# Expert stage: the left rows of a block's fourth unit built ahead of the first gating

### What does this kernel compute?

```python
xn = _rmsnorm(x, norm_w)
q = (xn @ w_q.T).reshape(b, t, H, 2, DK)
sim1 = jnp.einsum('bthd,hkd->bthk', q[..., 0, :], keys[:, :, 0, :])
sim2 = jnp.einsum('bthd,hkd->bthk', q[..., 1, :], keys[:, :, 1, :])
# top 8 of each, then top 8 of the 64 sums: scores fs, experts fi (of 4096)
wd = expert_down[fi]
wu = expert_up[fi]
hidden = jax.nn.gelu(jnp.einsum('btd,bthkd->bthk', xn, wd), approximate=False)
hidden = hidden * jax.nn.relu(fs)
return jnp.einsum('bthk,bthkd->btd', hidden, wu)
```

### What was edited?

For every block but the first, the left rows of unit 3 are built directly ahead of the loop over pieces, right behind unit 2, and no longer after the gating of piece 0. The unit's other three steps move up from behind the gating of pieces 2, 4 and 6 to behind that of pieces 0, 2 and 4. No instruction is added or removed.

```diff
                     steps = {}
                     for u in range(early_units, NUN):
                         for m, step in enumerate(build(i, u, first)):
-                            steps[2 * m if not first else 4 * u - 7 + m] = step
+                            if not first and m == 0:
+                                step()
+                            else:
+                                steps[2 * m - 2 if not first else 4 * u - 7 + m] = step
                     for n in range(NP):
                         if n == 8:
                             low(i, 7, first)
```

### What did one profiled run look like?

One profiled execution on the slowest core, in us unless ns is written; L12 is line 12 of the kernel. 1 busy time (PEld: TensorE's weight loads), 2 busy tenths in 40 slices (PEclk: granted clock), 3 DMA queues, 4 the chain that ended last, 5 costly groups with the idle time before them and its releaser, 6 DMA issues. The chain is left out here.

```text
span 1800.4 us, 45937 instructions
## 1 busy us (share of the span) xinstructions
PE 1676.4 (93%) x16962; PEld 1411.2 (78%) x16962; DVE 1449.3 (80%) x4582; ACT 869.6 (48%) x2190; POOL 125.9 (7%) x240
## 2 busy tenths in 40 slices
PE   6899999999999999999946699999999999999999
PEld 5677777777777777777745588889888888898888
DVE  5487877887877787877885888888898888888896
ACT  2755556655556655556616244444444434444442
POOL 1000000000000000000009000000000000000000
PEclk9999999999999999999968799999999999999999
DMA  5011110011110011100500000000000000000000
GB/s 191 11 33 40 37 39 25 18 37 39 37 37 18 28 37 39 37 32 19 220 27 11 7 24 17 14 14 22 22 22 22 22 20 18 11 16 22 22 22 12
DMA packets 47253, 60.41 MB, mean 34 GB/s; under 512 B 5744, under 2 KB 38512, under 8 KB 46704
## 3 DMA queue, kind: packets, MB, share of 16 engines
q1 hardware_dynamic: 47216, 59.92, 10.2%
HBM read 43.98 MB, written 15.93 MB: 33 GB/s over the span
## 5 line engine op out<-in xcount | busy, mean ns | idle before, releaser
L1388 ACT ACTIVATE tok_h<-early 128x512 f16<-128x512 f32 x256 | 161.3, 630 | 307.2 <-DVE early L1512 306.8
L301 PE MATMUL ups<-upw_h,tok_l 128*128 128x256 f16 x1024 | 280.5, 274 | 20.9 <-DVE tok_l L1520 20.9
L302 PE MATMUL ups<-upw_l,tok_h 128*128 128x256 f16 x1024 | 280.2, 274 | 0.0
L303 PE MATMUL ups<-upw_h,tok_h 128*128 128x256 f16 x1024 | 280.2, 274 | 0.0
L302 PE MATMUL dps<-zb,wd_h 128*128 128x256 f16 x1024 | 279.1, 273 | 0.0
L301 PE MATMUL dps<-zb,wd_l 128*128 128x256 f16 x1024 | 279.1, 273 | 0.0
L303 PE MATMUL dps<-zb,wd_h 128*128 128x256 f16 x1024 | 279.1, 273 | 0.0
L1377 ACT ACTIVATE early<-dps,undo_d 128x512 f32<-128x512 f32 x256 | 176.0, 687 | 179.8 <-PE dps L303 178.4
L1512 DVE SCALAR_TENSOR_TENSOR early<-cps,g_s,early 128x512 f32<-128x512 f32 x256 | 189.5, 746 | 82.0 <-ACT early L1377 50.6
L532 ACT ACTIVATE prob<-sim,negmax 128x144 f32<-128x144 f32 x512 | 188.7, 391 | 38.4 <-DVE negmax L841 38.4
L1520 DVE TENSOR_TENSOR tok_l<-early,tok_h 128x512 f16<-128x512 f32 x256 | 174.6, 682 | 3.6
(11 more groups left out here) (216 smaller groups left out, 3742.1 us busy)
## 6 DMA issues: line engine op xcount, KB each, us to landing
xin<-in_L_attn_x SPq DMA_DIRECT2D x17, 256.0 KB, 3.6
z_scratch<-zhl SPq DMA_DIRECT2D x16, 256.0 KB, 2.0
share<-in_L_ffn_expert_down SPq DMA_DIRECT2D x16, 256.0 KB, 2.8
share<-in_L_ffn_expert_up SPq DMA_DIRECT2D x16, 256.0 KB, 3.0
xres<-in_L_attn_x SPq DMA_DIRECT2D x16, 256.0 KB, 2.7
out<-y SPq DMA_DIRECT2D x32, 128.0 KB, 1.7
early<-in_L_ffn_expert_down SPq DMA_DIRECT2D x1, 4096.0 KB, 12.5
rows<-in_L_ffn_expert_up SPq DMA_DIRECT2D x1, 4096.0 KB, 22.9
```

Source lines behind the costliest of these rows:

```text
L301: pe.matmul(outp, wl, xh, start=first, stop=False)
L302: pe.matmul(outp, wh, xl, start=False, stop=False)
L303: return pe.matmul(outp, wh, xh, start=False, stop=last)
L1388: act.activation(tok_piece(tok_h, n), tok_piece(g, n), ACT.Copy).then_inc(tok_hi, 1)
```

### What were the times without the change?

| | |
|---|---|
| median of 3 runs | 1801.17 us (1800.94 to 1801.49) |
| profiled execution | 1802.19 us, span 1800.4 us |
| PE busy | 1676.4 us, 93% |
| VectorE (DVE) busy | 1449.3 us, 80% |
| ScalarE (ACT) busy | 869.6 us, 48% |
| GpSimd (POOL) busy | 125.9 us, 7% |
| mean granted clock | 0.981 |

### Did it help?

Run time went down by 1.1%.

The changed kernel takes 1780.07 us, the median of five runs (1779.96 to 1781.85), against 1800.96 us for the kernel before in as many runs beside it (1800.09 to 1801.49): a ratio of 0.9886, 95% interval 0.9873 to 0.9900. The profiled execution has a span of 1780.1 us, 20.3 us less than before.

A forecast was written before the change was run, and what follows sets the result against it. TensorE was taken to bound the expert loop, but for one pause a block: 15 x 1.18 = 17.7 us saved, so 1801.2 - 17.7 = 1783.5 us. The range was 1781.5 to 1788 us.

The forecast's parts named there:

- What sets the time: Expert loop: TensorE sets the pace, busy 49.56 of 50.75 us a block; the missing 1.19 us is one pause, released by VectorE's tok_l.
- What removes the pause: VectorE's queue: unit 3's left rows, 2.20 us ahead of piece 1, move into 3.08 us of idle time without delaying the gating.
- How much is used: Behind piece 0: everything comes 2.20 us earlier, tok_l 1 us ahead of TensorE; 1 us turns into VectorE waits on later pieces.
- The pause in block 0: The longest of 16 listed pauses, 3.2 us, taken for block 0, which the change leaves alone.
- the price of the pause: TensorE's pauses in 15 blocks: 1.18 us each, 17.7 us in all, go altogether.
- The clock: Other side: without pauses, three blocks at clock 0.84 cost 28 us, kernel takes 1811 us; slower given 0.02.

### Why the prediction had the mechanism right and the size too small

**What sets the time.** The forecast said that TensorE sets the pace of the expert loop but for one pause in a block, and that this pause ends with VectorE's tok_l of piece 7. That held. The changed kernel's block is 49.39 us with no wait of TensorE listed, its median is 1780.07 us against 1800.96 us, and the 20.3 us by which the profiled span fell are 1.36 us in each of 14 changed blocks and 1.27 us in block 1.

**What removes the pause.** The forecast said that the left rows of unit 3, which held VectorE's queue for 2.20 us between the gatings of pieces 0 and 1, would fit into the 3.08 us in which VectorE waited for the last Gelu. They did: the wait is now 0.87 us, and the gating of piece 0 comes no later: it starts 0.12 us behind the end of the last Gelu in both traces. That they are the main cause is shown by two runs. With the left rows alone moved the kernel took 1780.82 us, as fast as with the whole change; with the three other steps alone moved up it took 1801.35 us, against 1801.30 us for the kernel before.

**How much is used.** The forecast let 1 us of the 2.20 us turn into waits of VectorE on later pieces. Of the 2.20 us, 1.36 us shortened the block and about 0.85 us stayed as margin; VectorE's waits for scatter pieces grew by 0.87 us a block. The margin is also read from the hand-over in one block of the changed kernel: tok_l of piece 7 is ready at 1454.69 + 1.47 = 1456.16 us, and TensorE takes it up at 1457.07 us, of which 0.06 us is the step from release to start that the kernel before showed too (1418.41 to 1418.47 us). A step of 1.00 us added to VectorE's queue, more than this margin by 0.15 us, made the block longer by 0.16 us; one of 1.80 us made it longer by 0.96 us.

**The pause in block 0.** The forecast took the longest of the 16 listed waits, 3.2 us, for block 0, which the change does not touch, and left it out. It is still there after the change, 3.16 us long.

**The step that failed: the price of the pause.** The forecast priced it by the listed idle time, 20.9 - 3.2 = 17.7 us over 15 blocks, 1.18 us each. The price was 1.36 us each and 1.27 us in block 1, 20.3 us in all. Taken off the 1801.2 us from which the forecast started, that makes 1780.9 us, below the range of 1781.5 to 1788 us that was given. The listed idle time begins only where the matmul before ends by the profile. That end is late for this purpose: a scatter piece is drawn 0.63 us long, but the first up matmul behind it starts after 0.47 us when nothing holds it up. A start that comes late by up to 0.16 us still falls inside the piece's bar and counts as busy time, and a longer pause is listed 0.17 us short. So PE was busy for 49.56 us in a block of the kernel before and for 49.39 us after, with the same 644 matmuls at a granted clock of 1.00.

The runs with an added step show both sides of this: a block longer by 0.16 us with no wait listed at all, and one longer by 0.96 us with a wait of 0.79 us. The right measure was in the trace of the kernel before: the scatter pieces around the pause start at 1416.65 and 1419.79 us, 3.14 us apart, and other neighbours 1.78 us apart. The difference is 1.36 us. The margin was mis-sized the same way, as 1 us and not 0.85 us: it was counted up to the drawn end of the piece, and without the 0.06 us from release to start.

The Trainium skill says in "Perfetto Trace Analysis", section "Identifying the Most-Contended Engine", that matmul busy share is no good measure of how close a kernel is to its limit, because matmuls are pipelined. This trace agrees, in a small way: in the kernel before, the busy time of 49.56 us a block held 0.17 us of pause. The Trainium skill's "TensorE: Matmul & The Clock Gate", section "Single matmul latency", gives (398 + N)/2.4 ns for one warm bf16 matmul, and "Back-to-back issue gap" gives N/2.4 + 2.5 ns for the isolated spacing; for N = 64, the matmul of a scatter piece, that is an estimate of 193 and 29 ns, 0.16 us apart. The trace draws one such matmul 193 ns long and starts 16 of them in 0.47 us, 0.029 us each, and the measured hidden part is 0.16 to 0.17 us. As the profile models its matmul ends, its 193 ns are no second measurement, but the longer blocks are.

**The clock.** The forecast gave a small chance to a slower kernel, with the clock granted less once the pause was gone. It did not happen: the mean over the profiled run is 0.981 before and after, and a block without a pause is granted 1.00, the full 2.4 GHz.

**What is left over.** The profiled spans differ by 20.3 us, which the 15 pauses make up. The medians differ by 20.9 us; the 0.6 us between is less than the runs of one kernel differ (1.4 us before, 1.9 us after), and its cause stays open.

### What carries over to other kernels?

Price a pause of TensorE from start to start: the distance between two neighbours around it, less the same distance where nothing waits. The idle column and the list of waits leave out what lies under the bar of the matmul before, here 0.17 us of 1.36 us each time, and a short pause, here one of 0.16 us, is not listed at all; a busy share near 100% doesn't exclude it. And when an engine waits at the start of a stage and is late at a later hand-over, move the work that stands between the two into the first wait: it is worth at most the pause that it ends, here 1.36 us of the 2.20 us moved, and the rest is margin.

### What did the runs show of the hardware that was not expected?

TensorE can lose time that shows only in the distance between starts, and not as idle time: a step of 1.00 us added on VectorE made every block 0.16 us longer, 49.55 against 49.39 us, with the PE busy for 49.55 us of it, no wait listed and the same granted clock of 1.00.
